# MoE combine: a matmul with the combine matrix against indirect accumulating DMAs into two DRAM sums

## The edit

The combine matmuls are dropped, and with them the routes' spreading, the combine matrix, and the scratch of expert rows. Instead, `dispatch` also multiplies each group's one-hot matrix with ten numbers for each row (tile number, row in the tile, gates in high and low part), 32 more matmuls of 320 columns. At the start of `experts` 40 small matmuls turn that so that every slot has its gate and its row number on its own partition, and VectorE makes DRAM row indices of it. Each output tile is scaled by its gate as it leaves PSUM, and GpSimd issues an indirect DMA that adds its 128 rows of 768 B to rows in DRAM. There are two sums, one for each half of the rows, begun with the residual; slots are put in such an order that the adds alternate between the sums: the five tiles of an expert go to sum 0, 1, both, 0 and 1, six adds in all. Each add waits for the one before it to the same sum. At the end each sum is copied to the output by one DMA. The parts of weights that GpSimd made are now made by ScalarE (high) and VectorE (low), the output weights' parts have two buffers, the hidden ring has 5 banks (4 before), the output ring 3 (2 before), and two output tiles stand ahead of the last four units of an expert.

```diff
+    c[:, C_TILE:C_TILE + NT] = np.arange(1, NT + 1)[None, :]
+    c[:, C_SPARE] = S // 2 + np.arange(P)
...
+            for half in range(2):
+                sp.dma_start(moe["sums"][half][0:S // 2, :].rearrange("(t p) d -> p t d", p=P),
+                             k.h[:, half * NT // 2:(half + 1) * NT // 2, :]).then_inc(moe["sums_begun"], 16)
...
-            moe["sel_loads"].wait(act)
-            nc.scalar.activation(moe["sel"][:, :, :], moe["sel_raw"][:, :, :], ACT.Copy)
...
+def slot_pieces(g):
+    half, first = g // (GRP // 2), g % (GRP // 2) * CAP
+    at = (half * P, 2 * P + half * CQ, 2 * P + (2 + half) * CQ, (3 + half) * P)
+    begin = (0, P, P + CQ, P + 2 * CQ, SLOTS // 2)
+    pieces = []
+    for i in range(4):
+        low, high = max(first, begin[i]), min(first + CAP, begin[i + 1])
+        if low < high:
+            pieces.append((slice(low - first, high - first), slice(at[i] + low - begin[i], at[i] + high - begin[i])))
+    return pieces
...
+    info = k.sb("slot_info", [P, NT, 2, INFO], F32R)
...
+            def write_info():
+                gate = moe["gate"][:, :, :].rearrange("p t (x e) -> p t x e", x=2)
+                high, low = info[:, :, :, 2:2 + E // 2], info[:, :, :, 2 + E // 2:INFO]
+                nc.vector.tensor_copy(info[:, :, :, 0], k.cst[:, C_TILE:C_TILE + NT].unsqueeze(2).to_broadcast([P, NT, 2])).then_inc(written, 1)
+                nc.vector.tensor_copy(info[:, :, :, 1], k.cst[:, C_PIDX:C_PIDX + 1].unsqueeze(2).to_broadcast([P, NT, 2])).then_inc(written, 1)
+                nc.vector.tensor_copy(moe["unit"][:, :], k.cst[0:INFO, C_ID:C_ID + INFO]).then_inc(moe["unit_made"], 1)
+                nc.vector.tensor_copy(high, gate).then_inc(written, 1)
+                dve.wait_ge(written, 3)
+                nc.vector.tensor_tensor(low, gate, high.bitcast(F32), ALU.subtract).then_inc(written, 1)
+            def keep_info(g):
+                for eh in range(2):
+                    dve.wait_ge(info_made, 2 * g + eh + 1)
+                    for c, at in slot_pieces(g):
+                        last = nc.vector.tensor_copy(moe["infoT"][:, eh * 4:(eh + 1) * 4, at],
+                                                     k.PS[0:INFO, B_INFO + eh, 0:EHALF].rearrange("p (e c) -> p e c", c=CAP)[:, :, c])
+                    last.then_inc(info_kept, 1)
...
-            nc.vector.tensor_copy(routes[:, :, 0, :], moe["place"][:, :, :]).then_inc(parted, 1)
-            nc.vector.tensor_copy(routes[:, :, 1, :], moe["gate"][:, :, :]).then_inc(parted, 1)
-            dve.wait_ge(parted, 2)
-            nc.vector.tensor_tensor(rest[:, :, :], moe["gate"][:, :, :], routes[:, :, 1, :], ALU.subtract).then_inc(parted, 1)
-            dve.wait_ge(parted, 3)
-            nc.vector.tensor_copy(routes[:, :, 2, :], rest[:, :, :]).then_inc(parted, 1)
-            dve.wait_ge(parted, 4)
-            nc.vector.tensor_tensor(routes[:, :, 3, :], rest[:, :, :], routes[:, :, 2, :], ALU.subtract).then_inc(parted, 1)
-            dve.wait_ge(turned, 2)
-            nc.vector.tensor_copy(moe["routesT"][:, 8 * P:16 * P], k.PS[:, 1, :].bitcast(BF16)[0:4 * E, 0:8 * P])
+                if g == 0:
+                    write_info()
+                if g >= 2:
+                    keep_info(g - 2)
+            keep_info(GRP - 2)
+            keep_info(GRP - 1)
...
-            te.wait_ge(parted, 5)
-            for b in range(2):
-                te.wait_ge(kept, n - 7 + b)
-                for i in range(8):
-                    last = nc.tensor.transpose(k.PS[:, b, :].bitcast(BF16)[0:4 * E, i * P:(i + 1) * P],
-                                               routes[:, 8 * b + i].rearrange("p r e -> p (r e)"), k.identb[:, :])
-                last.then_inc(turned, 1)
+                if g == 0:
+                    te.wait_ge(written, 4)
+                for eh in range(2):
+                    if g:
+                        te.wait_ge(info_kept, 2 * (g - 1) + eh + 1)
+                    for i in range(TPG):
+                        last = nc.tensor.matmul(k.PS[0:INFO, B_INFO + eh, 0:EHALF], info[:, g * TPG + i, eh, :], slots_of(i, eh),
+                                                start=i == 0, stop=i == TPG - 1)
+                    last.then_inc(info_made, 1)
...
-                        nc.scalar.activation(moe["xin"][:, eh * 4:(eh + 1) * 4, at, :, g, :],
-                                             k.PS[:, n % 8, 0:EHALF].rearrange("p (e s c) -> p e s c", s=ST, c=CT), ACT.Copy).then_inc(kept, 1)
+                        for c, to in slot_pieces(g):
+                            last = nc.scalar.activation(moe["xin"][:, eh * 4:(eh + 1) * 4, at, to],
+                                                        k.PS[:, n % RING, 0:EHALF].rearrange("p (e c) -> p e c", c=CAP)[:, :, c], ACT.Copy)
+                        last.then_inc(kept, 1)
                         n += 1
-            act.wait_ge(turned, 1)
-            nc.scalar.activation(moe["routesT"][:, 0:8 * P], k.PS[:, 0, :].bitcast(BF16)[0:4 * E, 0:8 * P], ACT.Copy)
...
+    RING, ORING = 5, 3
+    B_O = RING
+    FOUND = 12
+    EARLY = 2
+    AHEAD = 2
+    TILE_AT = (0, 3, 2, 1, 4)
+    SUMS_OF = ((0,), (1,), (0, 1), (0,), (1,))
+    SPLIT_WI, SPLIT_X, SPLIT_WO = 2, (4, 6), (8, 10)
+    LOW_WI = (4, 6)
...
+            for e in range(E - 1):
+                sp.wait_ge(wi_low, 2 * (e + 1))
+                load_expert(sp, a, moe, e + 1)
+            for half in range(2):
+                sp.wait_ge(added[half], 16 * 3 * E)
+                rows = slice(half * S // 2, (half + 1) * S // 2)
+                sp.dma_start(out[rows, :].rearrange("(p r) d -> p (r d)", p=P),
+                             moe["sums"][half][0:S // 2, :].rearrange("(p r) d -> p (r d)", p=P)).then_inc(stored, 16)
+            sp.wait_ge(stored, 16 * 2)
         @block.gpsimd
         def _(pool):
+            def add_rows(e, s):
+                for half in SUMS_OF[s]:
+                    n = 3 * e + sum(half in x for x in SUMS_OF[:s])
+                    pool.wait_ge(kept, ST * e + s + 1)
+                    if n:
+                        pool.wait_ge(added[half], 16 * n)
+                    at = TILE_AT[s] + half
+                    nc.gpsimd.indirect_dma_start(moe["sums"][half], bass.IndirectOffsetOnAxis(index[:, e, at:at + 1], 0),
+                                                 eo[:, e % 2, s, :], None, compute_op=ALU.add).then_inc(added[half], 16)
+            pool.wait_ge(found, FOUND)
+            pool.wait_ge(moe["sums_begun"], 16 * 2)
             for e in range(E):
-                pool.wait_ge(wo_parts, 3 * e + 2)
-                nc.gpsimd.tensor_tensor(wop[:, :, 1, :], wo[:, :, :], f(wop[:, :, 0, :]), ALU.subtract).then_inc(wo_parts, 1)
-                if e + 1 < E:
-                    if e >= 1:
-                        pool.wait_ge(made, UN * e)
-                    pool.wait_ge(wi_landed, 48 * (e + 2))
-                    nc.gpsimd.tensor_copy(wih[:, (e + 1) % 2], wi[:, :, :]).then_inc(wi_high, 1)
-                    pool.wait_ge(wi_high, e + 2)
-                    nc.gpsimd.tensor_tensor(wil[:, (e + 1) % 2], wi[:, :, :], f(wih[:, (e + 1) % 2]), ALU.subtract).then_inc(wi_low, 1)
+                for s in range(ST):
+                    add_rows(e, s)
...
+            def unit(e, u):
+                n, s, t = UN * e + u, u // NF, u % NF
+                if u == 0:
+                    te.wait_ge(x_low, 2 * (e + 1))
+                    te.wait_ge(wi_low, 2 * (e + 1))
+                if n >= RING:
+                    te.wait_ge(hid_low, n - RING + 1)
+                product_wx(nc, k.PS[:, n % RING, 0:SH], wih[:, e % 2], wil[:, e % 2], slice(t * P, (t + 1) * P),
+                           xh[:, e % 2], xl[:, e % 2], slice(s * SH, (s + 1) * SH)).then_inc(made, 1)
+            def tile(e, s):
+                m = ST * e + s
+                if s == 0:
+                    te.wait_ge(wo_parts, 4 * (e + 1))
+                te.wait_ge(hid_low, UN * e + (NF if s < EARLY else UN))
+                if m >= ORING:
+                    te.wait_ge(kept, m - ORING + 1)
+                else:
+                    te.wait_ge(found, FOUND)
+                out = k.PS[:, B_O + m % ORING, 0:2 * D]
+                rows = slice(s * P, (s + 1) * P)
+                for t in range(NF):
+                    mm(out, hh[:, t, rows], wop[:, e % 2, t].rearrange("p k d -> p (k d)"), start=t == 0, stop=False, skip_group_check=True)
+                    last = mm(out[:, 0:D], hl[:, t, rows], wop[:, e % 2, t, 0, :], start=False, stop=t == NF - 1, skip_group_check=True)
+                last.then_inc(outed, 1)
+            te.wait_ge(moe["unit_made"], 1)
...
+            for e in range(E):
                 for s in range(ST):
+                    at = (e % 4 * ST + s) * INFO
+                    last = mm(k.PS[:, B_O + e // 4, at:at + INFO], moe["infoT"][:, e, TILE_AT[s] * P:(TILE_AT[s] + 1) * P], moe["unit"][:, :],
+                              start=True, stop=True)
```

(181 more changed lines are left out.)

157 lines of the change are left out of this document (53 added, 104 removed).

## What the kernel has to compute

```python
# G = 8 groups of S = 256 rows, E = 8 experts, C = 80 slots for each expert and group, D = 192, F = 768
probs = softmax(x @ w_router); gate, idx = top_k(probs, 2)
prio_se = ...                                # slot of a row in its expert's queue, -1 if it is not sent there
dispatch = one_hot(prio_se, C)               # g s e c
combine = dispatch * gate_se[..., None]
expert_in = einsum('gsec,gsd->egcd', dispatch, xg)
h = relu(einsum('egcd,edf->egcf', expert_in, wi))
expert_out = einsum('egcf,efd->egcd', h, wo)
out = einsum('gsec,egcd->gsd', combine, expert_out)
return x + out
```

## Where the time went without the edit

| | |
|---|---|
| median of 3 runs | 870.26 us (868.08 to 870.38) |
| the profiled execution's own time | 868.19 us |
| its span in the trace | 866.4 us |
| mean granted TensorE clock | 0.909 of full speed |
| PE busy | 751.1 us (87%) |
| DVE, ACT, POOL busy | 567.7 us (66%), 440.3 us (51%), 93.5 us (11%) |
| DMA | 27.08 MB, mean 31 GB/s |

### One profiled run, no edit

The page is one execution under the profiler, slowest core; times in us unless marked ns, Lnnn a source line. Parts: engine busy times, 40 slices in busy tenths (PEclk is TensorE's granted clock), DMA queues, the critical chain, the costliest instruction groups (busy, mean ns, idle before and its releaser), DMA issues. The chain is left out here.

```text
span 866.4 us, 14231 instructions
## 1 busy us (share of the span) xinstructions
PE 751.1 (87%) x5343; PEld 520.6 (60%) x5343; DVE 567.7 (66%) x1260; ACT 440.3 (51%) x920; POOL 93.5 (11%) x65
## 2 busy tenths in 40 slices
PE   4598788989999999999948789999529899999998
PEld 4474433334443434433735669898319689999988
DVE  5755899897998989840782562366675666666512
ACT  0465234656777777889343278422447344445510
POOL 0300000000000000000012000000150333333400
PEclk9799568898999999999987589999769699999999
DMA  6000000000000000000110000000110234344322
GB/s 171 1 1 0 9 2 2 1 2 1 2 2 2 2 2 2 2 2 2 17 46 1 2 9 2 1 2 1 42 30 1 64 90 130 92 128 141 110 60 73
DMA packets 32734, 27.08 MB, mean 31 GB/s; under 512 B 6960, under 2 KB 30390, under 8 KB 32598
## 3 DMA queue, kind: packets, MB, share of 16 engines
q1 hardware_dynamic: 30316, 24.55, 10.2%
q10 hardware_dynamic: 2352, 1.63, 0.7%
HBM read 20.47 MB, written 5.51 MB: 30 GB/s over the span
## 5 line engine op out<-in xcount | busy, mean ns | idle before, releaser
L857 DVE TENSOR_REDUCE pmax<-PS 128x1 f32<-128x512 f32 (+3 forms) x432 | 252.5, 652 | 30.1 <-PE PS L783 18.9
L896 ACT ACTIVATE probs<-PS 128x512 f32<-128x512 f32 x408 | 212.2, 610 | 97.7 <-PE PS L817 66.1
L783 PE MATMUL PS<-ks,qs 48*128 48x512 f32 (+2 forms) x480 | 107.3, 478 | 11.7 <-DVE pmax L857 6.4
L843 PE MATMUL PS<-probs,v 128*32 128x512 f32 (+1 forms) x960 | 115.2, 562 | 1.5 <-ACT o L899 1.4
L817 PE MATMUL PS<-qs,ks 50*128 50x512 f32 (+1 forms) x480 | 96.3, 440 | 9.9 <-DMA qs<-mT 5.3
L783 PEld LDWEIGHTS PS<-ks,qs 48*128 48x128 f32 x480 | 48.4, 205 | 93.9 <-DVE pmax L857 51.5
L817 PEld LDWEIGHTS PS<-qs,ks 50*128 50x128 f32 x480 | 47.8, 199 | 48.3 <-ACT probs L896 17.9
L1811 PE MATMUL PS<-wo_parts,hid_high 128*128 128x384 f32 x240 | 69.8, 361 | 0.0
L342 POOL TENSOR_SCALAR xn<-h,mv,rstd 128x192 f32<-128x192 f32 x8 | 9.6, 1201 | 514.1 <-DVE rstd L371 402.9
L222 PE MATMUL PS<-xin_high,wi_high 128*128 128x320 f32 x192 | 61.7, 327 | 0.0
L1848 DVE SCALAR_TENSOR_TENSOR hid_low<-PS,hid_high 128x320 fp32r<-128x320 f32 x96 | 46.8, 491 | 22.2 <-ACT hid_high L1892 20.4
(11 more groups left out here) (261 smaller groups left out, 1350.3 us busy)
## 6 DMA issues: line engine op xcount, KB each, us to landing
wo<-in_L_ffn_wo SPq DMA_DIRECT2D x8, 576.0 KB, 5.3
expert_rows<-expert_out SPq DMA_DIRECT2D x40, 96.0 KB
moe_slots<-expert_rows SPq DMA_DIRECT2D x5, 768.0 KB, 7.0
wi<-in_L_ffn_wi SPq DMA_DIRECT2D x8, 384.0 KB, 3.6
wi<-in_L_ffn_wi SPq DMA_DIRECT2D x16, 192.0 KB, 4.1
xn<-in_pe ACTq DMA_DIRECT2D x4, 384.0 KB, 6.2
out<-h SPq DMA_DIRECT2D x4, 384.0 KB, 2.6
qs<-mT SPq DMA_DIRECT2D x48, 4.0 KB
```

The costliest lines, as they stand in the source:

```text
L783: mm = nc.tensor.matmul(k.PS[:, banks[i], at * width:(at + 1) * width], qs[rows, 2 * g + pair, qt * P:(qt + 1) * P], ks[rows, 2 * g + pair ...
L843: mm = nc.tensor.matmul(k.PS[HROW * j:HROW * (j + 1), B_PV, start:start + cols], v[:, kt, row:row + HROW], probs[n % PROBS][:, j, at:at + ...
L857: nc.vector.tensor_reduce(row[:, heads, kc], k.PS[:, bank, 0:width * len(pairs)].rearrange("p (a n) -> p a n", n=width), AX.X, ALU.max).th ...
L896: nc.scalar.activation(dst, src, ACT.Exp, scale=SCALE).then_inc(exped, 1)
```

## On the chip

Faster: a run takes 2.7% less time than it did.

The changed kernel takes 848.0 us (median of four runs, 845.97 to 848.39) against 870.3 us: faster, at a ratio of 0.973 with a 95% interval of 0.968 to 0.978. The profiled execution took 845.97 us, with a span of 843.9 us against 866.4 us, 22.5 us less.

A forecast was written before the change was run, and what follows sets the result against it. The prediction took TensorE to bound the experts and, after them, the combine alone to remain. It summed -33 (end) - 8 (spreading) + 5 (dispatch) + 13 (new tail) = -23 us, about 847 us, range 836 to 868.

The forecast's parts named there:

- main line: Among the experts TensorE sets the pace, busy all 20 us of each stretch; removing its combine and spreading matmuls gives the gain.
- The end: After the last expert store at 833.3 us: nearly all of 33 us goes, a tail of 13 us comes.
- The spreading matmuls: 40 matmuls on TensorE go: at least 6 us at the experts' mean pace, taken as 8 us saved.
- The moved splitting work: On VectorE: it loses the combine matrix and gains the low parts, about even, with no term in the sum.
- Dispatch: 32 more matmuls of 320 columns cost at most 8 us, taken as 5 since transposing the routes goes.
- The other side of the forecast: Adds of 8 us, or over 3.5 us of GpSimd each, stop TensorE: about 885 us; slower had chance 0.09.

## Review

### Why the prediction was right, and the step of it that missed

The prediction was 847 us, and the changed kernel took 848.0 us against 870.3 us. Its main line holds: TensorE set the pace, and the gain is TensorE's work taken off the path. Of its terms the one for the spreading was half of what was measured, and a cost of about 7 us on the other side was put at nothing. These two nearly cancelled, and so it is luck that the time came within 1 us of the forecast.

**The main cause.** Between TensorE's last expert matmul and the end of the span lay 33.9 us, 27.9 us of them the combine's matmuls. Now 14.0 us lie there, which is 19.9 us of the 22.5 us that the span lost. The second source is the spreading of the routes: with it left out of the kernel before, and the combine's matmuls kept, the experts and what leads up to them took 16.1 us less, and the kernel 851.75 us. What the change costs elsewhere takes most of that second gain back.

**The end, forecast at -33 + 13 us, was right in sum: -20 us forecast, -19.9 us measured.** The tail measured 14.0 us. Its parts were less exact. The forecast put an add at 5.5 us from issue to landing, worked out from 4.8 us for a plain store, but those 4.8 us were the landing of the reload of 768 KB; the last store itself had landed after at most 2.4 us. An add landed in 3.5 us. What made up for it is that three things stand one behind another: the wait for the earlier add to the same sum, the last add, and a copy of 5.7 us (estimated 5). Without any add the tail was 8.1 us, so the adds have 5.9 us of it. The Trainium skill, on the page "DMA: Bandwidth & Descriptors", section "Anatomy of one DMA", gives about 2.0 us plus bytes over 436 GB/s for a DMA issued by GpSimd, which for 96 KB is an estimate of 2.2 us. The trace has 3.5 us for an indirect add, counted from the start of the 1.54 us that GpSimd itself is busy: 1.3 us more, and no run shows what they are.

**The spreading matmuls, forecast at -8 us, were worth -16 us: the term that was mis-sized.** The prediction priced 40 of them at somewhat more than the mean of 20 us for 131 matmuls. But their own row in the kernel before had 12.8 us busy (402 ns each) and 5.0 us idle before them, 17.8 us together, which is near to what was measured. They have 512 columns where the others have 192 to 384. The period of an expert fell from 19.49 us to 17.48 us when its three pairs went, 0.67 us for a pair. Among the experts 13.6 us went, of which about 2.2 us are an estimate for TensorE's clock: in the first expert it was granted half its clock for 9.2 us with the spreading and for 4.8 us without. Another 2.5 us were ahead of the first unit. Of the idle time there little was gained, since TensorE without the spreading still waited 4.1 us for VectorE's parts of the inputs.

**The moved splitting work, forecast as "about even" on VectorE and so at nothing in the sum, gave back 6.4 us: the step that failed.** VectorE's busy share was indeed even (13 us of 20 us before and after), and the sum had no term for ScalarE, which rose from 9.2 to 11.7 us. What counted was the order in the queues. ScalarE's copy of the next weights (1.48 us), its copies of the next inputs (0.75 us each) and VectorE's subtraction (0.95 us) stood ahead of the hidden unit that the first output tile waits for. The chain of the changed kernel has this hole in six of the eight experts:

```profile
743.43 0.80 issue
744.22 0.41 PE PS L1837
```

and VectorE's timeline shows the piece that stands in front: the two low parts from 743.64 us on are units 5 and 6, and TensorE goes on at 744.22 us.

```profile
742.77 0.95 DVE L1875 TENSOR_TENSOR wi_low<-wi,wi_high 128x768 fp32r<-128x768 f32 x1
743.64 0.88 DVE L1892 SCALAR_TENSOR_TENSOR hid_low<-PS,hid_high 128x320 fp32r<-128x320 f32 x2
```

With VectorE's piece one unit later the hole was 0.41 us; with ScalarE's pieces behind too it was gone, and the experts took 143.5 us for 149.9 us. The old order without spreading took 142.5 us, so the deeper rings and the early output tiles did not shorten the experts beside it. Whether the added work on ScalarE and VectorE needs them, no run shows. The new order has one wait of 1.1 us, ahead of the last expert's later tiles, that the old one has not.

**Dispatch, forecast at +5 us, was +5.7 us** beside the kernel without spreading (31.2 us against 25.5 us), and +3.3 us beside the kernel before. The forecast was for the 32 added matmuls less the transposing of the routes, and that part was +3.9 us (25.3 us against 20.3 us and 1.1 us of transposing). The other +1.8 us had no term: the 40 small turning matmuls take 5.0 us, with 0.9 us idle before them, and stand where TensorE otherwise waited 4.1 us for VectorE.

**The other side of the forecast was real, and near.** It said that adds too slow for the experts would stop TensorE and give about 885 us. With the six adds of an expert in runs of three to each sum, in place of alternating, the kernel took 885.1 us: an add to the same sum started 4.23 us after the last on idle queues, one to the other sum 1.85 us after it, so six take 20.6 us or more against a period of 18.4 us. The same figure is chance, since the forecast's condition was another (an add of 8 us, or 3.5 us of GpSimd for each; measured were 3.5 us and 1.63 us). The alternation keeps each sum's chain at 3 x 4.23 = 12.7 us of that period. And with the low parts of the input weights left on GpSimd, between the adds, the kernel took 853.7 us, 5.7 us more. So without the alternation there is no gain at all, and with the low parts on GpSimd a smaller one, while the adds as they are cost TensorE nothing: without them its period stayed at 18.38 us.

What adds up: -19.9 (end), -16.1 (spreading, with its share of the clock), +5.7 (dispatch and turning), +7.4 (experts against the old order without spreading: 6.4 the queues' order, 1.0 the rest), +0.4 (ahead of dispatch), together -22.5 us, by which the span fell.

### What to carry to other kernels

A chain of accumulating DMAs to one tensor is priced by its step, landing plus what it takes to start the next, and not by bytes: divide it over two tensors, alternate, and compare the chain's time with the period of the engine that feeds it. When work moves to engines that are half idle, look at what stands in front of the instruction that the bottleneck waits for, since a busy share of 65% says nothing about it. And price matmuls that interrupt a stream by the busy and the idle time of their own row, or by the period with and without them, not by the mean of all matmuls. Before a landing time is taken from a view of a tensor, see which of the view's DMAs it belongs to.

### What the runs showed of the hardware that was not expected

An indirect add of 128 rows of 768 B landed after 3.5 us, while a plain store of the same 96 KB had landed after at most 2.4 us (issued at 833.3 us, the reload behind it at 835.7 us). Beside weight loads the add took up to 6.2 us, and a step to the same sum up to 6.5 us for 4.23 us on idle queues. And 48 of these adds, with 78 us of GpSimd's time, changed neither the period of TensorE nor the lengths of its waits. GpSimd's subtraction of 128x1536 took 4.0 us between adds, and 3.5 us in the kernel before. In the kernel before, TensorE's granted clock fell to 0.50 at about 672 us, while TensorE stood idle, and came back at 685.6 us. In the changed kernel it fell at about 679.1 us though TensorE was busy, with its 40 matmuls of 10 columns, which had begun at 675.12 us behind 0.9 us of idle time. The experts' first 9.2 us ran at 0.50 before the change, the first 5.8 us after it.
